# An adaLN transformer block on one core: the gates' modulation weights are asked for after batch 0's stacking transfers, and the gate product moves into the maximum pass

**Profile.** How to read it: one execution, slowest core, us unless ns; L and a number is a source line. 1 busy time by engine, 2 the same in 40 slices (tenths; PEclk the granted TensorE clock), 3 DMA queues, 4 the chain that set the end, 5 groups by cost and what they waited for, 6 DMA issues and landing times.

```text
span 305.5 us, 4879 instructions
## 1 busy us (share of the span) xinstructions
PE 254.1 (83%) x1816; PEld 181.7 (59%) x1816; DVE 212.2 (69%) x403; ACT 122.4 (40%) x189; POOL 121.8 (40%) x94
## 2 busy tenths in 40 slices
PE   1889179867879998998899989888978798978894
PEld 0286027762226888964288989633757773457892
DVE  6256246979599999948997995376999516874331
ACT  1003022162773023599700245996201699420130
POOL 7105210737950434156724241476314146247003
PEclk9999859795599999999999999999999999995999
DMA  6996969965152014322601146044030000010001
GB/s 214 394 390 226 131 87 281 415 172 73 40 96 29 0 41 66 41 55 51 89 0 71 39 78 79 5 68 71 2 103 6 0 3 23 14 69 2 0 0 69
DMA packets 19359, 27.41 MB, mean 90 GB/s; under 512 B 3329, under 2 KB 12673, under 8 KB 18825
## 3 DMA queue, kind: packets, MB, share of 16 engines
q1 hardware_dynamic: 19336, 27.11, 36.1%
HBM read 16.93 MB, written 2.11 MB: 62 GB/s over the span
## 4 chain that ended last, share of the span: by engine, by line
PE 36%; DVE 23%; issue 18%; ACT 10%; POOL 5%; DMA 5%; SPq 1%; POOLq 0%; DVEq 0%; ACTq 0%
PE gen_ps L892 10%; DVE mx L670 6%; PE pv_ps L871 5%; PE gen_ps L793 5%; ACT probs L529 5%; PE sc_ps L852 4%; PE gen_ps L766 3%; DVE shuf L647 3%; DMA wmod_sb<-in_wmod 2%; PE gen_ps L750 2%; DVE h_t L633 2%; PE gen_ps L752 2%; PE gen_ps L751 2%; DMA q_st<-pieces 2%; ACT L529 2%
## 5 line engine op out<-in xcount | busy, mean ns | idle before, releaser
L892 PE MATMUL gen_ps<-h_t,wmod_sb 128*128 128x128 f32 x512 | 62.1, 282 | 3.1 <-issue 2.2
L892 PEld LDWEIGHTS gen_ps<-h_t,wmod_sb 128*128 128x128 f32 x512 | 60.6, 198 | 6.1 <-DVE a_t L742 2.8
L529 ACT ACTIVATE probs<-sc_ps 128x1024 f32<-128x1024 f32 x48 | 46.2, 1021 | 10.9 <-PE sc_ps L852 9.0
L456 POOL TENSOR_SCALAR_AFFINE_SELECT probs<-probs 128x2048 f32<-128x2048 f32 x16 | 33.4, 2090 | 34.4 <-ACT probs L529 34.4
L670 DVE TENSOR_REDUCE mx<-sc_ps 128x4 f32<-128x640 f32 (+7 forms) x48 | 44.4, 948 | 0.3 <-PE sc_ps L827 0.2
L442 POOL TENSOR_TENSOR raw<-raw,rope_sb 128x512 f32<-128x512 f32 (+1 forms) x12 | 15.1, 1259 | 46.2 <-DVE shuf L647 46.1
L567 ACT ACTIVATE act_s<-gen_ps,b_sb 128x128 f32<-128x128 f32 x32 | 10.0, 364 | 53.7 <-PE gen_ps L892 53.7
L742 DVE SCALAR_TENSOR_TENSOR a_t<-gen_ps,b_sb,act_s 128x128 f32<-128x128 f32 x32 | 9.7, 346 | 31.1 <-ACT act_s L567 31.0
L793 PE MATMUL gen_ps<-h_t,wq_sb 128*128 128x128 f32 x256 | 30.3, 277 | 1.1 <-DVE h_t L633 1.1
L793 PEld LDWEIGHTS gen_ps<-h_t,wq_sb 128*128 128x128 f32 x256 | 29.2, 192 | 1.5 <-DVE h_t L633 1.3
L823 PE MATMUL sc_ps<-diag_sb 128*128 128x64 bf16 (+2 forms) x88 | 18.3, 210 | 10.7 <-DVE mx L670 8.9
(11 more groups left out here) (85 smaller groups left out, 459.3 us busy)
## 6 DMA issues: line engine op xcount, KB each, us to landing
wmod_sb<-in_wmod SPq DMA_DIRECT2D x12, 512.0 KB, 11.9
q_st<-pieces SPq DMA_DIRECT2D x24, 128.0 KB, 4.4
wmod_sb<-pieces SPq DMA_DIRECT2D x24, 128.0 KB, 4.4
x_sb<-in_x SPq DMA_DIRECT2D x4, 512.0 KB, 10.7
wmod_sb<-in_w SPq DMA_DIRECT2D x1, 2048.0 KB, 15.0
gate_sb<-gate_dram SPq DMA_DIRECT2D x8, 256.0 KB, 3.4
out<-x_sb SPq DMA_DIRECT2D x8, 256.0 KB, 2.0
k_st<-pieces SPq DMA_DIRECT2D x24, 64.0 KB, 2.8
```

The costliest lines, as they stand in the source:

```text
L456: nc.gpsimd.affine_select(out=v, in_=v, compare_op=ALU.is_ge, fill=0.0, base=0, pattern=[[0, NJ * G], [1, P]], channel_multiplier=-1).then ...
L529: nc.scalar.activation(probs[:, n % 3, j:j + 2], sc_ps[:, j:j + 2], ACT.Exp, scale=DH ** -0.5).then_inc(exp_done, 1)
L892: last = nc.tensor.matmul(bank[:, s * S + m * P:s * S + (m + 1) * P], w12_sb[:, k, col:col + P], h_t[1][:, k, t * P:(t + 1) * P], start=(k ...
```

**Timings so far.**

- median of 2 runs: 308.45 us
- the profiled execution's own time, and its span: 307.18 us, 305.5 us
- TensorE (PE) busy: 254.1 us, 83%
- VectorE (DVE) busy: 212.2 us, 69%
- ScalarE (ACT) busy: 122.4 us, 40%
- GpSimd (POOL) busy: 121.8 us, 40%
- mean granted TensorE clock: 0.944
- chain that ended last, by engine: PE 36%, DVE 23%, issue 18%, ACT 10%, POOL 5%, DMA 5%

**Computes.**

```
mod = (silu(c) @ wmod).reshape(4, 6, 1, 512)        # sa, ca, ga, sb, cb, gb
ga, gb = sign(ga) * max(|ga|, 0.25), same for gb    # the gates
h = layernorm(x) * (1 + ca) + sa                    # x: 4 x 256 x 512, f32
x = x + ga * attention(h)                           # 32 query heads, 8 kv heads of 16, rope, causal softmax
h = layernorm(x) * (1 + cb) + sb
x = x + gb * (silu-gated FFN with w12, b12, w3, b3)(h)
```

**Change tried.** The four transfers of `mods.2`'s weights leave SyncE's first list and head `load_rest`. The small constants of the maximum pass (`halves`, `ident16`, `diag`) are asked for ahead of `mods.1`'s weights. In the schedule `mods.2.0` stands behind `max.0.2` in place of ahead of `max.0.0`, for every engine: TensorE's product, VectorE's four operations on the gates (L594 to L599) and SyncE's store of them.

```
 FIRST:
-    tr.1.1.1 mods.2.0 max.0.0 max.0.1 qk.1.0 max.0.2 wsplit.0 max.0.3 neg.0.0 rot.1.0 max.0.4 qk.1.1 mt.0.0 low.1.0
+    tr.1.1.1 max.0.0 max.0.1 qk.1.0 max.0.2 mods.2.0 wsplit.0 max.0.3 neg.0.0 rot.1.0 max.0.4 qk.1.1 mt.0.0 low.1.0
...
             sp.dma_start(x_sb[:, 1], x[1]).then_inc(got_x[1], 16)
-            load_mod(1)
-            load_mod(2)
             sp.dma_start(halves_sb[:], halves).then_inc(got["halves"], 16)
             sp.dma_start(ident16_sb[:], ident16).then_inc(got["bf"], 16)
             sp.dma_start(diag_sb[:], diag16).then_inc(got["bf"], 16)
+            load_mod(1)
 
             def load_rest():
+                load_mod(2)
                 sp.dma_start(raw_w[0], wo.rearrange("p g n -> p (g n)")).then_inc(got["wo"], 16)
                 sp.dma_start(raw_w[1], w3.rearrange("p g n -> p (g n)")).then_inc(got["w3"], 16)
```

**Effect.** Slower: a run takes 2.2% more time than it did.

| | before | after |
|---|---|---|
| median of the runs | 309.51 us | 316.77 us |
| ratio, 95% interval | | 1.0217 [1.0169, 1.0264] |
| profiled execution: time, span | 307.18, 305.5 us | 316.02, 314.3 us |
| mean granted TensorE clock, profiled execution | 0.944 | 0.928 |
| TensorE, VectorE busy | 254.1, 212.2 us | 258.7, 207.5 us |

The interval lies clear of 1; whether the loss is above 2% it leaves open. Medians are of all executions, while ratios leave out those over 1.5% above the fastest of their kernel (381.93 us was one, of the kernel with the constants moved alone), so the two don't divide exactly.

What follows compares the result with a forecast made beforehand. The prediction followed a chain through TensorE's gate product, batch 1's first projection, then VectorE's maxima and negation. Negation -0.5 and stacking +1 gave about +0.5 us, so 309.0 us, 8 times in 10 between 305.8 and 312.5.

Steps and rivals of the forecast that it cites:

- The projection ends 3.7 us earlier, and the gain is given back: Batch 1's first projection on TensorE, without the gate product ahead: starts about 42.8, ends near 48, some 3.7 us earlier; gain then lost.
- The last quarter of the weights at 54, the product's end at 54.7: Gates' 2 MB take 5.2 us at 401 GB/s; product ends at 54.7, VectorE's four operations at 57.5, max.0.3 at 58.6.
- The negation slips ahead of the subtraction and ends at 60.0: VectorE's first negation just precedes GpSimd's subtraction for wo, which starts near 60; it ends at 60.0 for 60.5.
- way to a loss: Subtraction holds the negation's last operation to 64 (+3.5 us), stacking adds 1 to 2, half-clock projection +2: 315 us.
- The longer queue: SyncE's transfers behind the gates' weights land 5.2 us later: wo at 57.6, gates' store about 68.4; later stacking costs 1 us.
- +1 for the stacking, -0.5 for the negation: The forecast's two terms: later stacking crowds the second maxima's, +1 us; the negation ends earlier, -0.5; sum about +0.5 us.
- The constants: Small constants asked for earlier, ahead of weights: earlier weights and constants had no waiter, so no term in the sum.

**Why the prediction was wrong.**

**The main cause.** The gates' 2 MB of weights, asked for behind batch 0's stacking, come too late for the place that the product was given, and they push wo back with them. The batch's second pass began at 79.50 us for 72.90 (0.6 of the 6.6 us was there from the start of that execution). With only the weights asked for early again, it began at 73.08, and the kernel took 310.6 us, a ratio to the kernel before of 1.0086 [1.0049, 1.0123] in place of 1.0217 [1.0169, 1.0264]: the late asking is about 1.3% of the 2.2%. The rest comes from the product's place: with all transfers as before and only the product moved, 313.09 us, 1.0124 [1.0037, 1.021]. The prediction, 309.0 us, had let the gain of the move pay for the late weights, and put the whole at +0.5 us.

**"The projection ends 3.7 us earlier, and the gain is given back": right in kind.** Its read-out began at 48.72 for 51.72 us, 3.0 us earlier, as TensorE ran it at half clock for most of its length (5.81 us for 3.82). It was worth nothing. With the product moved alone, the first negation was held to 58.6 us by GpSimd's subtraction, as to 59.6 before.

**"The last quarter of the weights at 54, the product's end at 54.7": this step failed.** The weight loads for the last quarter began at 56.14 us, as it landed, and the product ended near 57.9. So 2.1 of the 3.2 us are late weights and 1.1 the clock. The landing was taken too early by the forecast's own figures: it let wo's 1 MB land at 57.6 right behind the weights, and at its 401 GB/s that leaves 55.0 for the weights and not 54. A start 5.2 us ahead of 54 lay among small stacking transfers, which filled the queue until near 50 us at 120 to 128 GB/s, in front of the weights now as in front of wo before. Then the quarters came 1.3 to 1.4 us apart, near 390 GB/s by 512 KB each, and the whole execution was 0.6 us late. The other term is the clock: TensorE, which had stood 3.04 us, ran at 0.50 from 54 to 56 us, and from the last landing to the product's end it took 1.8 us where 0.7 had been forecast. With the weights early the whole product took 3.63 us at full clock; before it took 5.76 at half clock, a row that was there to be used.

**"The negation slips ahead of the subtraction and ends at 60.0": this step failed with it.** GpSimd's subtraction for wo began at 60.58 us, for about 60 forecast; the negation at 61.87, behind it. Its first operation took 3.25 us, where it took 0.18 us in the three kernels in which the subtraction wasn't running at that time; it ended at 66.0. The prediction had this race as its way to a loss, with the last operation caught and not the first; it rated it too low, as it put the subtraction's start and the negation's end both at about 60 us. Late by 5.5 us at the negation's end (66.0 for 60.5), the pass then lost 1.2 us more: TensorE had stood 3.61 us for the negation and ran the next projection in 5.06 us for 3.84, which the prediction had named in its way to a loss too. The Trainium skill's page "SBUF — State Buffer", section "Who interferes with whom", states that VectorE shares its second port pair with GpSimd as an exclusive lock, and that an operation of VectorE in a two-port mode, or one with two SBUF inputs against a GpSimd one that reads SBUF, waits for the whole of the other when that was first. The traces agree as far as they go: the negation's first operation, a tensor_scalar on 128x32, was held to the subtraction's end in every kernel where it started inside it (3.25 to 3.94 us), and a pair of tensor_tensor products took 4.50 us under it for 0.87. In which mode the tensor_scalar ran no row shows.

**The longer queue: about right in size, and one of its waits left out.** The weights for wo came at 58.6 us (57.6 forecast). The gates' store had landed by 69.4 us (68.4 forecast), and the first maxima's stacking held nobody; the second one was asked for 6.8 us later, just as late as the pass. What was left out is that ScalarE takes wo in order: it stood 9.29 us until 58.60. When the product was moved further down, behind the first negation, that negation began at 52.55 us, and the kernel still took 315.62 us: ScalarE stood for wo until 59.79 with the read-out of K and V behind it, and the product then ran in front of the rest of the pass. With wo asked for ahead of the weights it took 314.1 us (1.0147 [1.0033, 1.0261]) and the second pass began at 77.71; with the weights early and another 2 MB ahead of wo 312.65 us (1.0101 [1.0037, 1.0166]). With the starts of the executions evened out, the second pass was 6.0 us late in the change, 4.6 with only the weights late, 1.8 with only wo late and 0.8 with neither. So by one trace of each the weights' wait is the longer. How the kernel's time divides between the two stays open, as the intervals overlap.

**"+1 for the stacking, -0.5 for the negation": the cost of the clock was missing.** With the product moved alone and the second pass only 0.2 us late at 73.10, the first product with a gate was 4.1 us late at 102.19. In between TensorE was about as busy as before but ran from 88 to 96 us at 0.56 to 0.58 of its clock, where before it had 1.00: eight transposes took 1.97 us for 1.09. The mean clock of that kernel's four runs was 0.923 to 0.929, that of seven runs of before 0.934 to 0.949. What the engine did before that is plain in the trace (it stood 4.29 us for the negation and ran the next projection at half clock), but that this alone led to the later stretch wasn't isolated. What the other traces show fits it: from 92 to 96 us the clock was 0.56 with the weights early and 0.86 in the change, both with the negation held, and 1.00 in the three kernels in which the negation was free. Before the change the negation was held too, but TensorE had batch 1's K and V products to do meanwhile, and the clock there was 1.00. In the change as it stands the same stretch gives 1.9 us of loss (8.5 us late at the gate product, at 106.59 for 98.10, less 6.6).

**The constants** ahead of the weights were forecast to have no waiter, and nothing speaks against it: the product's move with them ahead measured 1.0086, without 1.0124. Alone they measured 1.0138 [0.9992, 1.0283], which decides nothing.

The forecast's sum was +0.5 us, its range 305.8 to 312.5; the measured median was 316.77 beside 309.51. The strongest way to a loss that it named, 315, was nearly the one that came, by the same race and the same half clock. That the totals are so near is in part luck: it counted 1 to 2 us for stacking that held nobody, and not the 1.9 us behind the second pass.

**What to carry to other kernels.**

Before a load is moved back, find the transfers that stand ahead of it in the queue and their own rate: here small ones at 120 GB/s, not the 400 of the bulk loads. Check that landings forecast one behind the other fit their sizes, and add the half clock of an engine that will have stood waiting. A load put in front of others delays all of those too; look up each in-order engine that waits for one of them, as one wait can hide another and taking away one may win little. Work brought forward into a stretch whose end is set elsewhere only moves TensorE's idle time, and idle time may cost clock later.

**What the runs showed of the hardware that was not expected.**

A VectorE operation of 128x32 elements, 0.18 us by itself, lasted to the end of a 4.5 us subtraction of GpSimd whenever it began inside one: 3.25 to 3.94 us near the start of wo's, 0.35 us near the end of a later one (at 73.92 us in the kernel before). VectorE's maxima over PSUM, beside wo's subtraction, kept their times (1.21 us for 128x1024 at 60.62, just after it began, and 1.21 us in the kernel with wo ahead, where it had ended 4 us before).

Equal busy shares hid a halved TensorE: 4.00 of 4 us busy from 92 to 96 us in two kernels, with 36 matmuls in the one and 24 in the other, the clock being 1.00 and 0.58.
